# First thresholds of the top-k search computed on GpSimd instead of VectorE

## What was changed

The subtraction that gives the first threshold leaves VectorE's program (`first_guess` is removed with its three calls) and stands in GpSimd's, ahead of the four gap instructions of the same tile. GpSimd waits for the guesses before the first one of a pass. VectorE waits for the row maxima of tile s-1 before it reads the first scores of tile s, where it waited for them in `first_guess`.

```diff
@@ gpsimd, turn_to_gaps(s)
                     pool.wait_ge(max_ready, PRIMED + NB * g + s + 1)
                     pool.sem_inc(pool_turns)
+                    if plan.search[s]:
+                        if plan.search0[s] == 0:
+                            pool.wait_ge(guess_in, PRIMED + 16 * g + 16)
+                            pool.sem_inc(pool_turns)
+                        nc.gpsimd.tensor_tensor(thr[:, s % 3], row_max[:, s % 2], guess[:, 0, plan.tile[s]], ALU.subtract).then_inc(thr_ready[0], 1)
                     for r in range(R):
@@ vector, read_scores(s, piece)
                     dve.wait_ge(scores_ready, PRIMED + CH * g + ch + 1)
+                    if ch == plan.chunk0[s]:
+                        dve.wait_ge(max_ready, PRIMED + NB * g + s)
@@ vector
-                def first_guess(s):
-                    dve.wait_ge(max_ready, PRIMED + NB * g + s + 1)
-                    if plan.search[s]:
-                        V.tensor_tensor(thr[:, s % 3], row_max[:, s % 2], guess[:, 0, plan.tile[s]], ALU.subtract).then_inc(thr_ready[0], 1)
...
                 take_max(0)
-                first_guess(0)
...
                         assert not ahead
-                        if k + 1 < NB:
-                            first_guess(k + 1)
                         rounds(k - 1)
...
                             better_guess(k, 1)
-                        if k + 1 < NB:
-                            first_guess(k + 1)
```

## The computation

```python
draft = einsum('bhqd,bhkd->bhqk', qr, kr) + causal
num_remain = max(min(Sq, 128), Sq - int(Sq * 0.9))
_, draft_indices = top_k(draft, num_remain)
# mask: 0 at draft_indices, -inf elsewhere and in the causal future
scores = einsum('bhqd,bhkd->bhqk', qr, kr) / sqrt(HD) + mask
out = einsum('bhqk,bhkd->bhqd', softmax(scores), v)
return x + out @ Wo.T + ffn(xn)
```

## Baseline

| | before |
|---|---|
| time, median of 3 runs | 5998.3 us |
| the profiled execution's own time | 5996.2 us |
| its span in the profile | 5994.1 us |
| TensorE busy | 3890.3 us (65%) |
| VectorE busy | 3918.8 us (65%) |
| ScalarE busy | 3127.3 us (52%) |
| GpSimd busy | 1664.4 us (28%), 999 instructions |
| mean granted TensorE clock | 0.663 of full speed |

### Its profile

The page is one execution under the profiler, slowest core; times in us unless marked ns, Lnnn a source line. Parts: engine busy times, 40 slices in busy tenths (PEclk is TensorE's granted clock), DMA queues, the critical chain, the costliest instruction groups (busy, mean ns, idle before and its releaser), DMA issues. The chain is left out here.

```text
span 5994.1 us, 82729 instructions
## 1 busy us (share of the span) xinstructions
PE 3890.3 (65%) x20996; PEld 1970.1 (33%) x20996; DVE 3918.8 (65%) x16193; ACT 3127.3 (52%) x5068; POOL 1664.4 (28%) x999
## 2 busy tenths in 40 slices
PE   6498885765276527655365676567526655665999
PEld 5344442333033313332133233233313332332444
DVE  2233225887788778877788788788868886884000
ACT  1011113785378537856386687478627865873000
POOL 0000002442144224423243344244314433441000
PEclk8799885565556655665566566556655665666999
DMA  2301010000000000000000000000000000002111
GB/s 90 134 29 43 36 43 23 4 4 17 2 5 4 17 2 4 4 17 4 2 4 14 8 4 4 17 5 4 13 6 5 4 13 8 4 4 86 71 71 59
DMA packets 84896, 133.13 MB, mean 22 GB/s; under 512 B 24749, under 2 KB 63297, under 8 KB 79714
## 3 DMA queue, kind: packets, MB, share of 16 engines
q1 hardware_dynamic: 53478, 80.75, 3.9%
q10 hardware_dynamic: 30876, 46.65, 2.1%
HBM read 82.53 MB, written 44.83 MB: 21 GB/s over the span
## 5 line engine op out<-in xcount | busy, mean ns | idle before, releaser
L855 POOL TENSOR_TENSOR near<-side,gap 128x512 f32<-128x512 fp8e4 (+14 forms) x480 | 1070.3, 2248 | 2186.8 <-DVE prob L1203 1930.8
L1000 ACT ACTIVATE junk<-gap,thr 128x512 fp8e4<-128x512 f32 (+14 forms) x960 | 1202.6, 1253 | 301.1 <-DVE thr L1102 258.7
L885 PE MATMUL at_ps_s<-at_kt,at_qt 32*128 32x512 f32 (+3 forms) x2560 | 998.1, 915 | 425.4 <-DVE gap L1065 383.5
L917 PE MATMUL at_ps_o<-pt,v_sb 128*32 128x128 f32 x8704 | 601.5, 360 | 727.0 <-ACT pt L984 720.8
L1117 DVE MAX8 cand<-near 128x8 f32<-128x128 f32 (+20 forms) x5280 | 931.8, 252 | 89.1 <-POOL near L855 82.5
L905 PE MATMUL at_ps_t<-at_id_sb,prob 128*128 128x128 f32 x4352 | 960.7, 373 | 0.0
L1065 DVE TENSOR_SCALAR_CACHE_REDUCE gap<-at_ps_s 128x1024 f32<-128x1024 f32 (+7 forms) x768 | 670.5, 910 | 310.1 <-PE at_ps_s L892 202.5
L1000 ACT ACTIVATE side<-gap,thr 128x512 fp8e4<-128x512 f32 (+14 forms) x480 | 600.4, 1251 | 456.5 <-DVE thr L1107 444.1
L841 POOL TENSOR_SCALAR gap<-gap,row_max 128x1792 f32<-128x1792 f32 (+15 forms) x512 | 594.1, 1177 | 673.1 <-DVE row_max L1072 371.1
L905 PEld LDWEIGHTS at_ps_t<-at_id_sb,prob 128*128 128x128 f32 x4352 | 682.6, 191 | 262.4 <-issue 231.8
L984 ACT ACTIVATE pt<-at_ps_t 128x512 f32<-128x512 f32 x1088 | 623.9, 589 | 245.9 <-PE at_ps_t L905 245.1
(11 more groups left out here) (164 smaller groups left out, 3770.0 us busy)
## 6 DMA issues: line engine op xcount, KB each, us to landing
qk_d<-qk SPq DMA_DIRECT2D x16, 1024.0 KB, 3.9
xin<-x SPq DMA_DIRECT2D x16, 512.0 KB, 3.9
xt_d<-xt ACTq DMA_DIRECT2D x16, 512.0 KB, 2.6
h_xt<-xt_d ACTq DMA_DIRECT2D x4, 2048.0 KB, 14.0
w_sb<-wqk SPq DMA_DIRECT2D x8, 1024.0 KB, 6.7
at_kt<-qk_d SPq DMA_DIRECT2D x8, 1024.0 KB, 5.2
at_qt<-qk_d SPq DMA_DIRECT2D x128, 64.0 KB, 1.9
at_d<-ot ACTq DMA_DIRECT2D x128, 64.0 KB, 1.6
```

What stands on the lines that cost most here:

```text
L855: nc.gpsimd.tensor_tensor(near[:, r % 2, 0:n], side[:, r, 0:n], gap_of(s, r, n), ALU.mult).then_inc(near_ready, 1)
L885: mm = pe.matmul(ps_s[:, ch % 2, k:k + w], qt[rows, s % 4], kt[rows, k0 + k:k0 + k + w], start=True, stop=not diagonal, skip_group_check=True)
L917: mm = pe.matmul(ps_o[HD * r:HD * (r + 1), 0:P], v_sb[:, j], pt[:, b % 2, bass.ts(r, P)], start=(j == 0), stop=(j == plan.tile[s]), skip_g ...
L1000: nc.scalar.activation(signs, gap_of(s, r, N), ACT.Sign, bias=thr[:, s % 3, r:r + 1], scale=-ODD, accum_out=sums[:, s % 2, n, r:r + 1], sa ...
```

## Forecast, written ahead of the run

The prediction took VectorE and ScalarE taking turns as the bound, with GpSimd idle between bursts. Its terms gave 5998 - 16 - 10 + 2 = 5974 us; it said 5977, range 5955 to 5999.

## Measured

New time over old: 0.9905, so faster.

The change made the kernel 55 us faster: 5941.82 us (median of 4 runs, 5937.12 to 5949.35) against 5996.75 us for the kernel before in the same comparison. The ratio is 0.9905, 95% interval 0.9888 to 0.9922. The profiled execution has a span of 5935.1 us, at the same mean granted TensorE clock as before (0.664 against 0.663).

What follows compares the result with a forecast made beforehand.

Steps and rivals of the forecast that it cites:

- VectorE's subtraction was slow because it waited for GpSimd's running instruction: At the first-threshold subtraction on VectorE: 66.1 us in 120 pieces of 551 ns, each waiting for GpSimd's running instruction.
- its own example: The subtraction from 2955.85 to 2957.67 beside the 2048-column gaps, said to end with the first of four gap instructions.
- Of 56 us taken from VectorE only 16 reach the end: VectorE's removed subtraction: about 56 us after overlap, some 2 us saved in each of eight heads' passes, 16 us.
- meets the last gap instruction at the settling: At L1144 in the widest tiles: VectorE arrives while GpSimd is still busy, so 0.2 of 1.8 us is left.
- its wait for ScalarE's probes: VectorE's later wait in 48 of 120 tiles, 113.8 us in all, claimed to lengthen by what VectorE saves.
- The small instruction costs GpSimd 0.25 us and the start 2 us: One added GpSimd instruction before the gaps; ScalarE waits for it before a pass's first searched tile, 8 x 0.25 = 2 us.
- The small instruction lets VectorE's next operation through early: Later tiles, between gather and gaps: VectorE waits 0.25 us instead of 0.5 to 1.0; half counted, 10 us gained.
- The strongest way to the other side: Later gaps make VectorE wait one more GpSimd instruction in about five tiles a pass: 32 us lost, 6014 us; slower 0.12.

## Afterwards

### Why the prediction reached only a third of the gain

The forecast was 5977 us, 20 us below the 5996.75 of the kernel before in the same comparison, with a range down to 5955; the kernel took 5941.82. The main cause of the gain is the turn that the small subtraction opens on GpSimd. There it stands between two long instructions, and VectorE's chain of small operations gets through one long instruction earlier. With an unused subtraction of that size added there and nothing taken from VectorE, the kernel took 5956.88 us, 41 us less than before; with the subtraction moved to GpSimd, but behind its gap instructions, it took 5975.50, only 22 us less. The forecast had this step and gave it 10 us. Below, a pass is one of the eight passes of the attention loop; its wide tiles are those in the middle, its narrow tiles those at both ends. Point by point:

- **VectorE's subtraction was slow because it waited for GpSimd's running instruction.** Right. It took up to 1.82 us against 0.14 undisturbed. With GpSimd's gap instructions cut in two, the 120 subtractions fell from 66.1 to 36.1 us; placed before the gaps start, they took 19.6 us. The forecast read its own example one instruction off: the subtraction from 2955.85 to 2957.67 came 0.17 us after the second gap instruction began and ended with that one (2953.72 + 2 x 1.96 = 2957.64), not with the first. The Trainium skill, "SBUF — State Buffer", section "Who interferes with whom", says that GpSimd's only port is VectorE's second pair, that a VectorE instruction with two SBUF inputs contends with a GpSimd instruction that reads SBUF, and that the pair is an exclusive lock. By that rule the trace agrees: the waits end with a GpSimd instruction, and the MAX8 of the picking rounds, which have one input and run under the gaps in the wide tiles, show none (223 to 256 ns in all 1440).
- **Of 56 us taken from VectorE only 16 reach the end.** Nearly right in sum. With the subtraction behind the gaps on GpSimd, so that only its absence from VectorE counts, the kernel gained 22 us; in the changed kernel the wide tiles, where this part acts, gave 8 x 2.7 = 21 us. What counts there is the wait more than the work: with the subtraction kept on VectorE, but done before the gaps start, the wide tiles gained 2.7 us a pass as well, and the narrow tiles lost 2.1 of them again (5991.54 us). As forecast, VectorE then meets the last gap instruction at the settling: its first operation went from 20.5 to 37.8 us, so 17 of the 66 us came straight back. Not as forecast, its wait for ScalarE's probes hardly grew (113.8 to 114.9 us); another 11.3 us came back as idle time before the picking rounds (15.0 to 26.3).
- **The small instruction costs GpSimd 0.25 us and the start 2 us.** Right within the estimate: 202 ns each, and ScalarE's wait for the first gaps of the passes went from 147.4 to 150.0 us.
- **The small instruction lets VectorE's next operation through early; "in about five tiles a pass; I count half, 10 us".** This is the step that failed, in its size; the half had no reason given. GpSimd's gather of the tile before is followed at once by the gaps in these tiles, and each of the three dependent operations of VectorE's refinement (the correction of a threshold from the first probe) waited for one GpSimd instruction. With a 0.20 us instruction in between, the second one no longer does: its group fell by 22.7 us, in five places of a pass by 0.89, 0.78, 0.57, 0.36 and 0.25 us. The third operation fell by 7.2 us, of which 0.59 us a pass stand in the first tile of a pass, which the forecast did not count. The forecast's own price for five full places, 20 us, covers most of the 22.7. Almost all of these 30 us arrived, because ScalarE waits for the refinement: its idle time there fell from 258.7 to 228.2 us, and the narrow tiles of the changed kernel gave 8 x 4.0 = 32 us of the 55. VectorE's own wait behind those probes doesn't absorb it: with the small instruction alone it even fell, from 113.8 to 96.8 us.
- **The strongest way to the other side, one more GpSimd instruction of wait in the narrow tiles.** Didn't happen: the third operation still waited for one there, 0.90 us instead of 0.96, never for two.

The forecast also stands 3 us above its own sum, 5974, without a term for them. That 55 us is close to the 56 us of instruction time removed is chance: only about 21 of it come from that removal.

The small instruction alone also gained 1.1 us a pass in the wide tiles, and this is a matter of phase. It makes the gaps start 0.2 us later, so VectorE's subtraction, which had come 2.13 us after their start and just missed the first boundary at 1.96 us, comes at 1.93 and takes 0.14 us instead of 1.82; in the tile before it is 0.14 instead of 1.66. The settling takes part of that back. The two steps of the pipeline that hold these places are shorter by 0.7 and 0.3 us in each of the eight passes, which is nearly all of the 1.1. In other tiles the subtraction got slower (0.92 us instead of 0.14 in one of the narrow ones), so this part is luck of the tile sizes and not a rule.

### What to carry to other kernels

Look for small VectorE operations whose mean is far above their median: here 551 against 176 ns. Each waited for the one GpSimd instruction that ran, so the length of GpSimd's instructions and their order set VectorE's latency. A short GpSimd instruction where VectorE's dependent chain passes can be worth more than it costs: here 24.3 us on GpSimd against some 34 to 41 us of the kernel's time. Count a wait by the chain that it stands in. The 30 us taken from operations for which ScalarE waited arrived in full; of the 66 us taken elsewhere about 21 did, and the rest was in good part found again at the next meeting points.

### What the runs showed of the hardware that was not expected

- 120 useless instructions of 0.20 us on GpSimd made the kernel 41 us faster, by a ratio of 0.9929 (0.9913 to 0.9945). A VectorE operation that waits gets its turn at the boundary between two GpSimd instructions, also when more of them stand ready behind: 0.95 us behind a gap instruction of 1.00, and 0.57 behind one of 0.62 when they are cut in two.
- Cutting GpSimd's gap instructions in two made them cost 122.6 us more in sum (716.7 against 594.1) and the kernel 26 us faster.
- A TENSOR_SCALAR of 4 columns with one input waits like a subtraction of two: 1.32 us instead of 0.17 at the settling that meets the 2048-key gaps, ending with the last of them. The Trainium skill, "SBUF — State Buffer", section "Who interferes with whom", lists `tensor_scalar` among the operations that can take the shared pair in a 2-port mode; by that rule the trace agrees, down to four columns.
